# Two-layer decoder on one core: bf16 term splitting spread over three engines, experts cut at multiples of 128 rows, second-layer weights loaded early

### Which function is being tuned?

```python
x = x + L0_attn(layernorm(x))       # q, k, v = rmsnorm(h) @ w_q, w_k, w_v; q, k scaled by a rope factor
x = x + L0_xattn(...)
x = x + L0_ffn(layernorm(x))        # 8 experts, top 2, at most 320 rows per expert and batch
x = x + L1_attn(layernorm(x))       # qkv = h @ W_qkv + b_qkv; relative position embeddings
x = x + L1_xattn(...); x = x + L1_ffn(...)
# in L0_ffn, for each expert e and batch b (c: 320 slots, m: 256, h: 896)
h1 = einsum('ebcm,emh->ebch', dispatch, w1); h3 = einsum('ebcm,emh->ebch', dispatch, w3)
expert_out = einsum('ebch,ehm->ebcm', silu(h1) * h3, w2)
```

### What does the change do?

In the opening, ScalarE casts the high and the middle term and GpSimd subtracts for the low one; VectorE keeps the rotation and the first subtraction. GpSimd's update of x (16 tiles) moves from the opening to the first attention. The value matmuls move into the opening, two tiles after each of the last eight products. The opening loads only the first group's queries and keys; the second group's loads are issued in the attention block. The experts' items are cut so that heights are 256, 384 or 640 rows, with 40 tiles in all where there were 45, and 10 weight loads of an expert where there were 9. The second chain reuses scratch tiles of the first. Weights and biases of the second projection are loaded into a tile of their own at the end of the experts' block, and the bias arithmetic is done there.

```diff
+        self.pre = self.sb("pre", [P, 2048])
+        self.w1 = self.pre[:, 0:DC * 3 * D].rearrange("p (c n) -> p c n", c=DC)
+        self.bv1 = self.pre[:, 1536:1792]
+        self.bc1 = self.pre[:, 1792:1798]
+        self.rc1 = self.pre[:, 1798:1800]
+        self.rv1 = self.pre[:, 1800:1832].rearrange("p (z d) -> p z d", z=2)
...
+                    for n, name in enumerate("kv"):
+                        sp.dma_start(self.emb[:, n, :], k.d["L1_attn_rel_emb_" + name][0:P, :]).then_inc(self.s_emb, 16)
+                        for z, row in ((0, 0), (1, NR - 1)):
+                            sp.dma_start(self.ends[:, n, z, :],
+                                         k.d["L1_attn_rel_emb_" + name][row:row + 1, :].to_broadcast([P, HD])).then_inc(self.s_emb, 16)
...
-                        if i >= half:
+                        if half <= i < half + 3:
                             for c in range(4 * (i - half), 4 * (i - half) + 4):
-                                load(sp, c // (2 * TERMS), c % (2 * TERMS))
-                    for n, name in enumerate("kv"):
-                        sp.dma_start(self.emb[:, n, :], k.d["L1_attn_rel_emb_" + name][0:P, :]).then_inc(self.s_emb, 16)
-                        for z, row in ((0, 0), (1, NR - 1)):
-                            sp.dma_start(self.ends[:, n, z, :],
-                                         k.d["L1_attn_rel_emb_" + name][row:row + 1, :].to_broadcast([P, HD])).then_inc(self.s_emb, 16)
+                                load(sp, 0, c)
...
-                    for s in s_first:
-                        sp.wait_ge(s, 16 * 2 * TERMS)
+                    sp.wait_ge(self.s_cst, 16)
...
+                    def value(t):
+                        if t == 0:
+                            pe.wait_ge(s_xt, NT // 2)
+                        for c in range(DC):
+                            last = nc.tensor.matmul(ps[:, t // KB, t % KB * self.NV:(t % KB + 1) * self.NV], xT[:, c, t * P:(t + 1) * P],
+                                                    w[:, c, self.NW - self.NV:self.NW], start=(c == 0), stop=(c == DC - 1))
+                        last.then_inc(s_mmv, 1)
...
+                        if i >= U - KB:
+                            value(2 * (i - U + KB))
+                            value(2 * (i - U + KB) + 1)
...
+                    def middle(i):
+                        rows = units[i][0]
+                        act.wait_ge(s_res, i + 1)
+                        nc.scalar.activation(parts[0:rows, i % NB, 1, :], res[0:rows, i % NB, :], ACT.Copy).then_inc(s_mid, 1)
+
+                    def values(b):
+                        act.wait_ge(s_mmv, KB * b + KB)
+                        nc.scalar.activation(va[:, b * KVH:(b + 1) * KVH, :, 0:HD].rearrange("p g k d -> p k g d"),
+                                             ps[:, b, :].rearrange("p (k g d) -> p k g d", g=KVH, d=HD), ACT.Copy).then_inc(s_v, 1)
...
                     normed(0)
-                    for g in range(1, G):
-                        turned(g - 1)
+                    normed(1)
+                    for g in range(2, G):
+                        turned(g - 2)
                         normed(g)
+                    turned(G - 2)
                     turned(G - 1)
-                    for i in range(U):
-                        high(i)
+                    for i in range(U + 1):
+                        if i < U:
+                            high(i)
+                        if i:
+                            middle(i - 1)
+                        if i == U - 3:
+                            values(0)
+                    values(1)
...
-                    def update(t):
-                        pool.wait_ge(s_inv, 2 * (t // 4) + 2)
-                        pool.wait_ge(s_xs, t + 1)
-                        nc.gpsimd.tensor_scalar(x[:, t, :], x[:, t, :], inv[:, 0, t:t + 1], shift[:, 0, t:t + 1], ALU.mult, ALU.add)
-
...
-                    for t in range(KB):
-                        update(t)
                     for i, (rows, *_) in enumerate(units):
                         pool.wait_ge(s_res, i + 1)
                         if i >= NB:
                             pool.wait_ge(s_st[i % NB], 16 * (i // NB))
-                        nc.gpsimd.tensor_copy(parts[0:rows, i % NB, 1, :], res[0:rows, i % NB, :]).then_inc(s_mid, 1)
-                        if i < KB:
-                            update(KB + i)
+                        pool.wait_ge(s_mid, i + 1)
+                        nc.gpsimd.tensor_tensor(parts[0:rows, i % NB, 2, :], res[0:rows, i % NB, :], parts[0:rows, i % NB, 1, :],
+                                                ALU.subtract).then_inc(s_lo, 1)
                     pool.wait_ge(s_id, 16)
-                    pool.wait_ge(s_cst, 16)
...
-                    def low(i):
-                        rows = units[i][0]
-                        dve.wait_ge(s_mid, i + 1)
-                        dve.wait_ge(s_res, i + 1)
-                        if i >= NB:
-                            dve.wait_ge(s_st[i % NB], 16 * (i // NB))
-                        nc.vector.tensor_tensor(parts[0:rows, i % NB, 2, :], res[0:rows, i % NB, :], parts[0:rows, i % NB, 1, :],
-                                                ALU.subtract).then_inc(s_lo, 1)
...
-    FILLS = ("value0", "value1", "wa", "ctx", "wp", "g", "rel")
...
+        for t in range(NT):
+            nc.gpsimd.tensor_scalar(k.x[:, t, :], k.x[:, t, :], self.inv[:, 0, t:t + 1], self.shift[:, 0, t:t + 1], ALU.mult, ALU.add)
...
+                for c in range(2 * TERMS):
+                    load(sp, 1, c)
...
-                nc.vector.memset(zero[:, :], 0.0).then_inc(s_zero, 1)
...
-        self.toT = k.sb("turned0" + tag, [P, DC, GT * P], ctx=ctx)
+        self.toT = before.toT if before else k.sb("turned0" + tag, [P, DC, GT * P], ctx=ctx)
...
-    AHEAD = 3
-    items = ([(e, (0,)) for e in range(AHEAD)] + [(e, (1,)) for e in reversed(range(AHEAD))] +
-             [(e, (0, 1)) for e in range(AHEAD, E - 2)] + [(E - 2, (0,)), (E - 1, (0,)), (E - 2, (1,)), (E - 1, (1,))])
+    AHEAD = 4
+    EVEN = CAP // P * P
+
+    items = ([(e, ((0, 0, EVEN),)) for e in range(AHEAD)] +
+             [(e, ((0, EVEN, CAP - EVEN), (1, 0, CAP))) for e in reversed(range(AHEAD))] +
+             [(e, ((0, 0, CAP), (1, 0, CAP))) for e in range(AHEAD, E - 2)] +
+             [(e, ((0, 0, CAP), (1, 0, CAP - EVEN))) for e in (E - 2, E - 1)] +
+             [(e, ((1, CAP - EVEN, EVEN),)) for e in (E - 2, E - 1)])
+    height = [sum(rows for _, _, rows in parts) for _, parts in items]
...
+                sp.dma_start(k.bv1[:, :], k.d["L1_attn_b_qkv"][2 * D:3 * D].rearrange("(a n) -> a n", a=1).to_broadcast([P, D])).then_inc(s_b1, 16)
+                sp.dma_start(k.bc1[:, 0:4], k.d["L1_attn_b_qkv"][0:2 * D].rearrange("(s p) -> p s", p=P),
+                             allow_slow_non_contiguous=True).then_inc(s_b1, 16)
+                for z, row in ((0, 0), (1, NR - 1)):
+                    for h in range(HG):
+                        sp.dma_start(k.rc1[h * HD:(h + 1) * HD, z:z + 1], k.d["L1_attn_rel_emb_k"][row:row + 1, :].rearrange("a d -> d a"),
+                                     allow_slow_non_contiguous=True).then_inc(s_b1, 16)
+                    sp.dma_start(k.rv1[:, z, :], k.d["L1_attn_rel_emb_v"][row:row + 1, :].to_broadcast([P, HD])).then_inc(s_b1, 16)
+                sp.dma_start(k.w1[:, :, :], k.d["L1_attn_W_qkv"].rearrange("(c p) n -> p c n", p=P)).then_inc(s_w1, 16)
+                sp.wait_ge(s_w1, 16)
...
-                        if n >= len(items) - 2 and f == FC0 - 1:
-                            g = n - len(items) + 2
...
+                        if n == len(items) - 1 and f in (1, FC0 - 1):
+                            g = int(f > 1)
...
+                dve.wait_ge(s_b1, 16 * (2 + 2 * HG + 2))
+                by_head = k.bv1[:, :].rearrange("p (h d) -> p h d", d=HD)
+                nc.vector.tensor_tensor(by_head, by_head, k.rv1[:, 0, :].unsqueeze(1).to_broadcast([P, H, HD]), ALU.add)
+                nc.vector.tensor_scalar(k.bc1[:, 0:2], k.bc1[:, 0:2], HD ** -0.5, None, ALU.mult)
+                nc.vector.tensor_scalar(k.bc1[:, 4:6], k.bc1[:, 2:4], k.rc1[:, 1:2], None, ALU.add).then_inc(s_zone1, 1)
+                dve.wait_ge(s_zone1, 1)
+                nc.vector.tensor_scalar(k.bc1[:, 2:4], k.bc1[:, 2:4], k.rc1[:, 0:1], None, ALU.add).then_inc(s_bias1, 1)
+                dve.wait_ge(s_bias1, 1)
...
-                    load_weights(sp)
...
-                    pe.wait_ge(s_w, 16)
...
-                    act.wait_ge(s_be, 1)
```

More of the change, by code:

```diff
@@ L177, in run @@
             parts = k.sb("parts0", [P, NB, 3, 512], BF16, ctx=ctx)
[L178 to L181, removed]
+            (s_id, s_rope, s_w, s_nw, s_ws, s_stat, s_aggr, s_var, s_sd, s_inv, s_shift, s_xs, s_tr, s_xt, s_mm, s_f, s_hi, s_res,
+             s_mid, s_lo, s_mmv, s_v) = (k.sem("s_op_" + n) for n in (
```

(44 more changed lines are left out.)

91 lines of the change are left out of this document (39 added, 52 removed).

### Where does the old version spend its time?

How to read it: one execution, slowest core, us unless ns; L and a number is a source line. 1 busy time by engine, 2 the same in 40 slices (tenths; PEclk the granted TensorE clock), 3 DMA queues, 4 the chain that set the end, 5 groups by cost and what they waited for, 6 DMA issues and landing times. The chain is left out here.

```text
span 1826.4 us, 34505 instructions
## 1 busy us (share of the span) xinstructions
PE 1583.4 (87%) x12872; PEld 1079.0 (59%) x12872; DVE 1031.6 (56%) x2087; ACT 881.7 (48%) x1466; POOL 580.1 (32%) x838
## 2 busy tenths in 40 slices
PE   6579998878579999999966489999999999997888
PEld 2433333347456777777743267777777777776544
DVE  6477777525332111111344688888888878883656
ACT  4036666642331111111124378878888878873431
POOL 5201111121403000000332455555555555543111
PEclk9589999987779999999977789999999999999999
DMA  4711211030112133222113678868789687755101
GB/s 129 232 23 24 45 23 24 1 127 1 61 40 89 62 127 112 87 68 74 58 52 106 206 189 215 211 196 195 205 202 207 196 199 200 197 149 182 47 12 35
DMA packets 208342, 210.32 MB, mean 115 GB/s; under 512 B 19604, under 2 KB 186274, under 8 KB 208050
## 3 DMA queue, kind: packets, MB, share of 16 engines
q1 hardware_dynamic: 203313, 194.49, 39.0%
q0 software_dynamic: 4864, 13.64, 2.2%
HBM read 126.06 MB, written 81.81 MB: 114 GB/s over the span
## 5 line engine op out<-in xcount | busy, mean ns | idle before, releaser
L1477 DVE CUSTOM_DVE_ANT_0 prob<-ps,dev 128x1024 f32<-128x1024 f32 x256 | 311.5, 1217 | 7.2 <-DMA skew_p<-prob 4.9
L1374 ACT ACTIVATE prob<-prob,nmax 128x1024 f32<-128x1024 f32 x256 | 293.3, 1146 | 20.2 <-DVE nmax L1477 19.9
L1306 PE MATMUL ps<-cst,prob 128*128 128x128 f32 x2048 | 278.9, 277 | 1.5 <-ACT probT L1381 0.9
L2123 PE MATMUL ps<-xeT,w 128*128 128x320 f32 x896 | 253.7, 444 | 0.9 <-ACT xeT L2158 0.9
L1306 PEld LDWEIGHTS ps<-cst,prob 128*128 128x128 f32 x2048 | 227.3, 141 | 44.3 <-issue 21.8
L1491 DVE COPY probT<-ps 128x512 f32<-128x512 f32 x256 | 176.3, 689 | 100.6 <-PE ps L1306 100.5
L1061 DVE TENSOR_REDUCE nmax<-ps 128x1 f32<-128x128 f32 (+7 forms) x256 | 184.0, 753 | 74.7 <-PE ps L957 73.4
L1022 ACT ACTIVATE pT<-ps 128x512 f32<-128x512 f32 (+3 forms) x384 | 166.1, 495 | 111.0 <-PE ps L978 108.7
L2123 PEld LDWEIGHTS ps<-xeT,w 128*128 128x128 f32 x896 | 174.1, 196 | 75.6 <-issue 8.4
L2170 ACT ACTIVATE xT_c<-ps 128x320 f32<-128x320 f32 (+1 forms) x91 | 45.4, 499 | 329.7 <-PE ps L2123 329.7
L1381 ACT ACTIVATE probT<-ps 128x512 f32<-128x512 f32 x256 | 151.3, 591 | 101.5 <-PE ps L1306 101.3
(11 more groups left out here) (317 smaller groups left out, 2212.6 us busy)
## 6 DMA issues: line engine op xcount, KB each, us to landing
dev<-skew_u SPq DMA_DIRECT2D x128, 256.0 KB, 3.9
skew_p<-prob SPq DMA_DIRECT2D x128, 256.0 KB, 3.2
w<-in_L_ffn_w SPq DMA_DIRECT2D x27, 896.0 KB, 6.0
skew_u<-cst SPq DMA_DIRECT2D x64, 256.0 KB, 4.1
wr<-skew_p SPq DMA_DIRECT2D x128, 128.0 KB, 3.0
qs<-qd SPq DMA_DIRECT2D x96, 128.0 KB, 3.8
ks<-kd SPq DMA_DIRECT2D x48, 256.0 KB, 5.8
qd<-parts SPq DMA_DIRECT2D x16, 384.0 KB, 3.1
```

Of the source, the lines that this page charges most:

```text
L1306: last = nc.tensor.transpose(ps[:, ring_bank(job), kb * P:(kb + 1) * P], prob_tile(t, (4 * h + kb) * P, (4 * h + kb + 1) * P), k.c("ident"))
L1374: nc.scalar.activation(prob_tile(t, 0, S), prob_tile(t, 0, S), ACT.Exp, bias=nmax[:, t % 4:t % 4 + 1], scale=-1.0).then_inc(s_exp, 1)
L1477: nc.vector.tensor_tensor_reduce(out=prob_tile(t, 0, S), in0=scores, in1=dev_tile(t), scale=-1.0, scalar=3.0e38, op0=ALU.add, op1=ALU.min, ...
L2123: last = nc.tensor.matmul(ps[:, a + z * wide + h, 0:CAP], w[:, j, c, f * P:(f + 1) * P], xeT[:, c, h * CAP:(h + 1) * CAP], start=(c == 0), ...
```

### How long did it take before?

| | |
|---|---|
| device time, median of 3 (lowest) | 1837.6 us (1833.18) |
| the profiled execution's own time | 1828.24 us |
| its span | 1826.4 us |
| PE busy | 1583.4 us (87%) |
| DVE busy | 1031.6 us (56%) |
| ACT busy | 881.7 us (48%) |
| POOL busy | 580.1 us (32%) |

### What did the forecast say?

The queue was taken to bound the opening, VectorE's maxima the attention's head, the tensor engine the experts, ScalarE's wait the second projection. Gains 6 + 8 + 14 + 12 = 40 us from 1837.6 gave about 1797; predicted 1796 us, range 1778 to 1815.

### What happened to the run time?

Faster: a run takes 2.4% less time than it did.

The changed kernel took 1791.31 us (median of 4; 1789.38 to 1792.13) against 1836.84 us for the kernel before on the same chip: a ratio of 0.9757, interval 0.9738 to 0.9776. One of the four executions of the kernel before took 3277.03 us; the ratio leaves it out, and the median of the other three is 1836.08 us. By the medians the change is thus worth about 45 us. The traces have less to show: the profiled span is 1789.3 us against 1826.4, so 37.1 us are to be found.

The account below looks back on a forecast made before the run.

Parts of the forecast that it names:

- The four places I named: Opening, head of the first attention, experts and second projection, predicted to gain 6, 8, 14 and 12 us.
- The opening: 6 us forecast: Opening ended with the queue; twelve loads leave, value matmuls join, products end near 50, last store near 58: 6 us gained.
- The head of the attention: 8 us forecast: First attention's head loses 14.1 us of value matmuls; VectorE's row maxima then set the pace, so 8 us gained.
- The experts: 14 us forecast: Experts, tensor engine full: 16 us gained from fewer down-projection tiles, less 2 us for additions in the last item.
- The term for the tiles: Experts: five of 45 down-projection tiles go, each 14 matmul instructions and 3.2 us: 16 us gained.
- The term for the additions: Experts: 2 us deducted for the additions that now stand in the middle of the last item.
- The second projection: 12 us forecast: Second projection: ScalarE's 14.1 us wait goes with early weights and biases, less a slower clock at the start: 12 us.
- The way to the other side: Second batch's chain stalls tensor engine under 256-row items, GpSimd's low term stretches opening: 1840 us; within 2% given 0.37.

### Why was the prediction right, and where its terms were not?

I predicted 1796 us (1778 to 1815) and a kernel just beyond 2% faster; it was 1791.3 us, 2.4% faster. The four places I named are the four that hold the gain. Their sizes were off by up to a factor of 2.5, in both directions: two terms were too small by 3.7 and 4.8 us, two too large by 3.3 and 7.1. That the sum came out close, 40 us forecast against 37.2 between the two traces and about 45 between the medians, is in good part luck. The 8 us between the last two figures are how far the profiled execution of the kernel before was below its own median, and no trace tells their place.

**The main cause.** Four stages became shorter: the opening by 9.7 us, the head of the first attention by 12.8, the experts by 10.7, the change into the second projection by 4.9. The largest single part is the experts' new cut: with the old cut alone put back their stage took 457.96 us instead of 440.44, 17.5 us more. The stage as a whole won less, because the additions of batch 0 in the middle of the last item took 5.8 us back.

**The opening: 6 us forecast, 9.7 measured.** The reason was right, the queue and not the arithmetic set its end: with the second group's twelve loads alone put back the first attention began 6.3 us later (4.9 to 6.5 us against the changed kernel and four variants that leave its opening alone, where it began at 54.8 to 56.4 us). The value matmuls, which I put among the products at 6 to 7 us, took 8.3 us there, and I had thought that they would hold the end near 58 us. They moved it by 2.3 us: putting them back at the attention's head brought the start from 54.98 to 52.66. What I gave nothing for is the new order of ScalarE's work, which normalizes a group of x before it copies the transposes of the one before. With the values, the split and the queue as before, the opening ended at 60.5 us instead of 64.7, and the whole of these 4.2 us is there at the start: the last 36 matmuls of the products began at 23.28 us instead of 27.64, and from their end to the first score it took 20.8 and 20.6 us. This term alone is larger than the 3.7 us by which I was off.

**The split over three engines, from which the change has its name**, I counted only as relief of VectorE. With it alone undone the opening ended 0.3 us later; with the values out of the way too, it was worth 1.1 us. Openings with the same code differ by up to 1.6 us, so neither is a gain that is shown. It took work from an engine that was not the limit.

**The head of the attention: 8 us forecast, 12.8 measured.** I held that VectorE's row maxima would set the pace once the values were gone. They do (VectorE was busy for 21.6 of the 24 us from 55 to 79), but they need less than my 8 us implies: with the values alone put back, the stretch from the first score to the first transpose of maxima took 37.20 us instead of 23.99, where minus 8 would have left 29. So 13.2 of the 14.1 us of value matmuls had stood on the path. The same matmuls take 8.3 us in the opening, at a granted clock of 1.00 against 0.50 at the head. Moving them was a gain of 10.9 us net between these two traces (9.4 to 10.9 with the traces of other kernels with this opening), and that is the second largest part.

**The experts: 14 us forecast (16 for tiles, less 2), 10.7 measured.** The term for the tiles held: five tiles of 14 matmuls each gave 17.5 us with the additions in the middle of the last item, and 16.6 us with them at its boundary (451.16 against 434.61). The term for the additions was mis-sized. With them alone moved back into the item before the last, the stage fell from 440.44 to 434.61 us, so they cost 5.8 us and not 2. In the middle of the item VectorE makes no hidden values for 6.5 us, the tensor engine waits 4.4 us, and its granted clock, 1.00 before the wait, is 0.50 in the 4 us after it and 0.83 in the next 4 (24 matmuls in 8.1 us, where 32 had taken 7.1).

**The second projection: 12 us forecast, 4.9 measured; the step that failed.** I took ScalarE's wait of 14.1 us for the biases as the price. It was no price: in that time the stage barrier, the weights and the tensor engine's first product, at a granted clock of 0.50, had to pass anyway. Only 4.8 of the 14.1 us came behind that product, and the tensor engine, with four buffers to run ahead, did not stop in them. What the stage won is the 4.9 us by which the first product follows the last down projection sooner. With the weights alone late that product came 4.8 us later. With the biases alone late ScalarE again waited 14.4 us; the tensor engine, now started early, had to wait 1.2 us for it, and from the first product to the second attention it took 66.6 us, where every other variant took 59.4 to 62.4. In the kernel before both were late, and the waits lay side by side. From the last down projection to the second attention it took 100.1 us there, 98.5 with the weights alone late, 100.1 with the biases alone late, and 93.0 to 96.7 with both early: either one alone keeps most of the loss, so both had to go.

**The way to the other side** did not happen. The chain of the second batch did not stall the tensor engine under the 256-row items: its last matmul came 66.3 us after the first up projection instead of 73.5, with 21.8 us of the tensor engine idle in between against 21.5 before. And GpSimd's low term is slower than its cast was (1.30 us on average against 0.76, at 128x512), but the opening ended 0.3 us later without it, not sooner.

### What carries over to other kernels?

Where two engines wait side by side for early loads, count the wait of the engine that then sets the pace, and expect little from taking away one of them alone. Ask of every wait what else ends just before it does: here 9.3 of 14.1 us had other work under them. An in-order DMA queue can be the limit of a stage whose engines all look busy: compare the end of its last issue with the end of the last arithmetic, and put loads that the next stage does not need first behind the barrier. A new order of work on one engine can be worth as much as the change it came with, so price it too. And give an engine its extra work where the next item's buffers cover it, at a boundary rather than in the middle of an item: here the same additions cost 5.8 us more in the middle than at the boundary, where a wait of 1.06 us was left.

### What did the runs show of the hardware?

A stretch that no variant touches came in two lengths. The chain of batch 0, from its first transpose to the first expert rows, took 101.0 to 101.2 us in both kernels and in eight variants, and 97.7, 98.2, 97.7 and 98.3 us in the other four. The step comes from the clock in two places near its start. These are windows of the changed kernel (long) over ten us each; the granted clock is the third number from the end.

```profile
364.00:374.00 10.00, 8.28 (x24) 6.73 (x25) 1.00 (x4) 1.19 (x2) 0.00 (x0) 0.50 0.77 275
...
384.00:394.00 10.00, 9.75 (x49) 6.36 (x49) 3.66 (x14) 4.17 (x8) 2.85 (x5) 0.83 0.01 2
```

And of the variant with the additions moved back (short), whose chain starts 0.75 us later:

```profile
364.00:374.00 10.00, 7.70 (x30) 6.40 (x31) 1.54 (x9) 1.20 (x2) 0.00 (x0) 0.66 0.72 246
...
384.00:394.00 10.00, 10.00 (x72) 8.11 (x71) 5.44 (x18) 3.82 (x9) 2.24 (x4) 1.00 0.01 2
```

In the short one the clock had risen within the first window (mean 0.66), in the long one it stayed at its lower level of 1.2 GHz (0.50), and the same 16 matmuls of the output projection took 6.75 us instead of 5.27. Later it was lower once more in the long one (0.83 against 1.00), and four matmuls of 512 columns took 3.66 us instead of 1.96. The two make 3.2 of the 3.3 us between these chains, and all ten long chains have both: 6.4 to 6.8 us and 3.5 to 3.7 us, against 5.3 to 5.6 us and 1.96 us in the four short ones. The Trainium skill (TensorE: Matmul & The Clock Gate, Part 1: The HAM clock gate) tells of a gate in front of the array that passes all or half of the clock's pulses by how busy the engine was; the trace agrees on the two levels. Which of the two lengths a variant gets was not traced to its edit. Differences under about 3 us between whole executions can thus come from a stage that was not changed.
